# Decoder block on one core: the order of the two norms of a tile, the place of the Wo split, and the form of DVE's high parts

## What was changed

In the finish pass DVE makes norm(i+1) before last(i); POOL's root, which both need, follows the same order, and the counts waited for follow it. In the attend pass one block of Wo is loaded and split per batch in batches 0 to 7 (load issued at head 2, split at head 6), with none ahead of the first batch. DVE's high parts are made by a tensor_scalar (times 1.0) that also accumulates a sum that nobody reads, in place of a copy; each waits for the one before it. The high part of head 2 moves from ACT to DVE (ACT has 2 of 8 heads, DVE 4; heads 3 and 7 have none). POOL waits for its preceding low part only before a Wo split.

```diff
--- before.py
+++ after.py
@@ -1070,11 +1070,11 @@
     TURN_AT = 18
     RECIP_AT = 20
     FULL = (3, 7)
-    HI_ACT = (1, 2, 4)
+    HI_ACT = (1, 4)
     HI_DVE = tuple(h for h in range(KV) if h not in HI_ACT + FULL)
     LO_POOL = tuple(h for h in range(KV) if h not in FULL)
     NE, NHI, NLO, NO = 4, 3, 3, 3
-    W_FIRST = 2
+    W_LOAD_AT, W_SPLIT_AT = 2, 6
 
     def upto(heads, g):
 
@@ -1091,6 +1091,7 @@
         wo_raw = [m.sb(f"wo_raw{i}", [P, D], F32) for i in range(2)]
         o_ab = [m.sb(f"o_ab{i}", [VW, 2, T], F32) for i in range(NO)]
         n_max = m.sb("n_max", [S, 2, REP, 4], F32)
+        e_sum = m.sb("e_sum", [KN, 1], F32)
         nm_hi = m.sb("nm_hi", [H, S], F32R)
         nm_lo = m.sb("nm_lo", [H, S], F32R)
         den = [m.sb(f"den{i}", [P, S], F32) for i in range(2)]
@@ -1186,14 +1187,12 @@
             for half in range(2):
                 fetch_qk(0, half)
             fetch_v(0)
-            for k in range(W_FIRST):
-                load_w(k)
             fetch_qk(1, 0)
             put_max(0)
             for n in range(B):
                 for h in range(KV):
-                    if n == 0 and W_FIRST + h < KV:
-                        load_w(W_FIRST + h)
+                    if h == W_LOAD_AT and n < KV:
+                        load_w(n)
                     if h == 0 and n + 1 < B:
                         fetch_qk(n + 1, 1)
                     if h == KV // 2 and n + 2 < B:
@@ -1225,19 +1224,16 @@
                                         ALU.subtract).then_inc(wo_lo_done, 1)
                 pool.wait_ge(wo_lo_done, k + 1)
 
-            for k in range(W_FIRST):
-                split_w(k)
             for g in range(KV * B):
-                if W_FIRST <= g < KV:
-                    split_w(g)
+                if g % KV == W_SPLIT_AT and g // KV < KV:
+                    pool.wait_ge(lo_pool, upto(LO_POOL, g - 1))
+                    split_w(g // KV)
                 if g % KV in LO_POOL:
                     await_hi(pool, g)
                     if g >= NLO:
                         pool.wait_ge(pv, g - NLO + 1)
                     nc.gpsimd.tensor_tensor(e_lo[g % NLO][:], e[g % NE][:], e_hi[g % NHI][:].bitcast(F32),
                                             ALU.subtract).then_inc(lo_pool, 1)
-                    if g < KV:
-                        pool.wait_ge(lo_pool, upto(LO_POOL, g))
 
         @block.scalar
         def _(act):
@@ -1287,8 +1281,8 @@
                         split_hi(g - 1)
                     if t == 1 and g - LAG - 1 >= 0:
                         take(g - LAG - 1)
-                    if t == 2 and n == 0 and W_FIRST + h < KV:
-                        split_w(W_FIRST + h)
+                    if x == KT * W_SPLIT_AT + 2 and n < KV:
+                        split_w(n)
                     if x == TURN_AT + 1 and n + 1 < B:
                         max_hi(n + 1)
             for g in range(KV * B - LAG - 1, KV * B):
@@ -1313,7 +1307,10 @@
                 dve.wait_ge(exped, KT * (g + 1))
                 if g >= NHI:
                     dve.wait_ge(pv, g - NHI + 1)
-                nc.vector.tensor_copy(e_hi[g % NHI][:], e[g % NE][:]).then_inc(hi_dve, 1)
+                if g > HI_DVE[0]:
+                    dve.wait_ge(hi_dve, upto(HI_DVE, g) - 1)
+                nc.vector.tensor_scalar(e_hi[g % NHI][:], e[g % NE][:], 1.0, None, ALU.mult, ALU.add,
+                                        accum_out=e_sum[:]).then_inc(hi_dve, 1)
 
             def invert(c):
                 for i in range(NO):
@@ -1516,11 +1513,13 @@
 
             split_lo(0)
             split_lo(1)
+            root(0)
             for i in range(NTILE):
-                root(2 * i)
                 if i + 2 < NTILE:
                     split_lo(i + 2)
                 root(2 * i + 1)
+                if i + 1 < NTILE:
+                    root(2 * i + 2)
 
         @block.scalar
         def _(act):
@@ -1566,7 +1565,7 @@
                 nc.vector.tensor_tensor(own[:], p_y[i % 2][:], own[:], ALU.add).then_inc(added, 1)
                 dve.drain()
                 layer_norm(nc, dve, own[:], stats, mv, var_eps, rstd, own[:], ready, rooted,
-                           2 * i + 1).then_inc(y2_done, 1)
+                           max(2 * i, 1)).then_inc(y2_done, 1)
 
             def last(i):
                 own = fin[i % 2]
@@ -1576,14 +1575,16 @@
                 nc.vector.tensor_tensor(own[:], lin[:], y2[i % 3][:], ALU.add).then_inc(fin_added, 1)
                 dve.drain()
                 layer_norm(nc, dve, own[:], stats, mv, var_eps, rstd, own[:], ready, rooted,
-                           2 * i + 2).then_inc(fin_done, 1)
+                           min(2 * i + 3, 2 * NTILE)).then_inc(fin_done, 1)
 
             quotients(0)
             quotients(1)
+            norm(0)
             for i in range(NTILE):
-                norm(i)
                 if i + 2 < NTILE:
                     quotients(i + 2)
+                if i + 1 < NTILE:
+                    norm(i + 1)
                 last(i)
 
         @block.tensor
```

## The computation

```python
x = layernorm(x + mlp(x))          # silu(x Wg), half of it zeroed per row, times (x Wu), then Wd
x = layernorm(x + cross_attention(x, ctx))   # 32 heads of 32, 8 kv heads, softmax, then @ Wo
x = layernorm(x + (x.astype(bf16) @ dequantized_w3.T.astype(bf16)).astype(f32))
```

## Baseline

| | |
|---|---|
| time, median of 3 runs | 2794.39 us (2790.82 to 2797.74) |
| profiled execution: its time, its span | 2799.27 us, 2797.5 us |
| mean granted TensorE clock | 0.939 |
| busy: PE / DVE / ACT / POOL | 2484.3 (89%) / 1264.6 (45%) / 1026.5 (37%) / 1310.1 (47%) us |
| attend pass | about 1990 to 2480 us of the span |
| finish pass | about 2480 us to the end |

### Its profile

How to read it: one execution, slowest core, us unless ns; L and a number is a source line. 1 busy time by engine, 2 the same in 40 slices (tenths; PEclk the granted TensorE clock), 3 DMA queues, 4 the chain that set the end, 5 groups by cost and what they waited for, 6 DMA issues and landing times. The chain is left out here.

```text
span 2797.5 us, 32188 instructions
## 1 busy us (share of the span) xinstructions
PE 2484.3 (89%) x12640; PEld 2133.6 (76%) x12640; DVE 1264.6 (45%) x1574; ACT 1026.5 (37%) x1507; POOL 1310.1 (47%) x595
## 2 busy tenths in 40 slices
PE   7999699999999999999999997599669899968886
PEld 7999699888998889988899886589446666536564
DVE  4852007830068300683006830643348888724543
ACT  2112236332363323633236331211147677721111
POOL 5433345845458454583545832300257667631110
PEclk9999899999999999999999998699679999979998
DMA  5554422324223232232422323664546666564451
GB/s 195 179 187 156 158 99 105 106 95 135 98 98 113 95 129 103 100 110 93 137 102 98 113 81 128 177 193 116 143 123 167 166 159 163 136 153 121 129 134 38
DMA packets 228521, 359.10 MB, mean 128 GB/s; under 512 B 107184, under 2 KB 163504, under 8 KB 227664
## 3 DMA queue, kind: packets, MB, share of 16 engines
q1 hardware_dynamic: 228368, 357.02, 42.1%
HBM read 277.57 MB, written 78.70 MB: 127 GB/s over the span
## 5 line engine op out<-in xcount | busy, mean ns | idle before, releaser
L689 POOL TENSOR_TENSOR gp_w_lo<-gp_raw,gp_w_hi 128x1024 fp32r<-128x1024 f32 (+2 forms) x268 | 642.2, 2398 | 605.3 <-ACT gp_w_hi L596 604.9
L58 PE MATMUL gp_acc<-gp_x_hi,gp_w_hi 128*128 128x448 f32 x1376 | 512.7, 373 | 25.5 <-POOL gp_w_lo L689 19.2
L59 PE MATMUL gp_acc<-gp_x_lo,gp_w_hi 128*128 128x448 f32 x1376 | 504.4, 367 | 0.0
L60 PE MATMUL gp_acc<-gp_x_hi,gp_w_lo 128*128 128x448 f32 x1376 | 503.7, 366 | 0.0
L1237 POOL TENSOR_TENSOR ap_e_lo<-ap_e,ap_e_hi 125x1344 fp32r<-125x1344 f32 x96 | 294.0, 3069 | 147.3 <-ACT ap_e_hi L1265 72.0
L596 ACT CAST gp_w_hi<-gp_raw 128x1024 fp32r<-128x1024 f32 (+2 forms) x268 | 273.2, 1022 | 215.3 <-PE gp_acc L60 156.3
L58 PEld LDWEIGHTS gp_acc<-gp_x_hi,gp_w_hi 128*128 128x128 f32 x1376 | 259.8, 189 | 47.3 <-issue 19.4
L58 PE MATMUL gp_acc<-gp_h_hi,gp_w_hi 128*128 128x448 f32 (+1 forms) x704 | 272.9, 388 | 21.2 <-POOL gp_w_lo L689 15.9
L1304 DVE TENSOR_REDUCE ap_n_max<-ap_p_s 112x2 f32<-112x750 f32 x256 | 236.7, 938 | 95.5 <-PE ap_p_s L1359 94.3
L334 DVE TENSOR_REDUCE gp_sel_unit<-gp_keys 112x4 f32<-112x2048 f32 x4 | 9.1, 2286 | 591.1 <-ACT gp_keys L609 591.1
L60 PEld LDWEIGHTS gp_acc<-gp_x_hi,gp_w_lo 128*128 128x128 f32 x1376 | 259.7, 189 | 20.8
(11 more groups left out here) (153 smaller groups left out, 4626.1 us busy)
## 6 DMA issues: line engine op xcount, KB each, us to landing
gp_raw<-in_w_gu SPq DMA_DIRECT2D x172, 512.0 KB, 3.2
gp_raw<-in_w_d SPq DMA_DIRECT2D x80, 512.0 KB, 3.3
cp_c_raw<-in_ctx_t SPq DMA_DIRECT2D x32, 750.0 KB, 6.6
q_scratch<-qp_q_out SPq DMA_DIRECT2D x64, 224.0 KB, 2.6
ap_qs<-q_scratch SPq DMA_DIRECT2D x32, 448.0 KB, 5.9
o_scratch<-ap_o_ab SPq DMA_DIRECT2D x64, 224.0 KB
ap_vs<-v_scratch SPq DMA_DIRECT2D x16, 773.4 KB
k_scratch<-cp_k_out SPq DMA_DIRECT2D x16, 752.0 KB
```

The source lines that it names most:

```text
L58: nc.tensor.matmul(out, wh, xh, start=first, stop=False)
L59: nc.tensor.matmul(out, wh, xl, start=False, stop=False)
L60: return nc.tensor.matmul(out, wl, xh, start=False, stop=last)
L689: last = nc.gpsimd.tensor_tensor(o, i, hi.bitcast(F32), ALU.subtract)
```

## Timing with the edit

Faster: a run takes 3.5% less time than it did.

The changed kernel takes 2695.89 us (median, 2689.56 to 2700.66) against 2792.61 us: ratio 0.9652, 95% interval 0.9625 to 0.968, so 97 us are gained. The profiled execution after has a span of 2687.8 us, 109.7 us under that of before; it is the shortest of its four executions (2689.56 us), and the one of before (2799.27 us) was 6.7 us above its median, so the two traces overstate the gain by some 13 us.

What follows compares the result with a forecast made beforehand. The finish pass was taken as bound by a loop per tile through DVE's norms and TensorE, the attend pass's batch 0 by waits for Wo. Gains of 62 + 26 - 3 = 85 us gave 2709 us, range 2690 to 2730.

Steps and rivals of the forecast that it cites:

- The first norm of the next tile leaves TensorE's path: Finish pass: the norm, some 4.6 us, starts about 10.3 us before the turn; the 3.83 us wait and slow stretch should go.
- The forecast of 15.3 us as TensorE's own work: Finish pass: TensorE alone needs 48 x 0.228 + 0.87 + 3.48 = 15.3 us per tile, against 20.55 us.
- The wait that the prediction gives, 3.83 us: Finish pass: TensorE stands 3.83 us before each tile's turn, awaiting DVE's first norm, and is slow behind it.
- 62 us for this pass, cut from 68 for late loads of the quotients: Finish pass: 13 tiles save up to 68 us; 62 counted, as quotients' loads have about 7 us instead of 16.
- 26 us for the first batch of the attend pass: Attend pass, batch 0: ACT's 65.9 us wait for Wo and TensorE's 30.5 us behind it leave the path; 26 us counted.
- 3 us given back by Wo loads that compete with those of Q and K: Attend pass: Wo loads compete with loads of Q and K in eight batches, costing 3 us.
- Nothing for the high parts: Attend pass: high parts' form and moved head put at nothing; TensorE's long waits are for the exponential, held behind Wo on ACT.

## Afterwards

### Why the prediction was right, and where its terms were off

The direction and the size held: 85 us were forecast, and 97 us measured. The main cause is the order of the two norms in the finish pass, alone worth 71.7 us (2730.77 us against 2802.45 us, ratio 0.9732, 0.9704 to 0.976); the second is the move of the Wo split out of the first batch, worth 38.6 us on top of it (2692.18 us with both and the high parts as before). Against them stand some 11 us that the new high parts cost. That 85 came so near to 97 is in part luck: two terms were too low by 10 and 13 us, and the cost of 11 us, which the forecast had at nothing, made up for half of that.

- *The first norm of the next tile leaves TensorE's path.* Right. TensorE stood before each turn because DVE finished the last norm of the tile first; now the norm is ready 5.5 us early, and a tile takes 15.26 us where it took 20.55. The forecast of 15.3 us as TensorE's own work (48 matmuls at 0.228 us, a turn of 0.87, a product of 3.48) was met. The wait that the prediction gives, 3.83 us, is that of the weight loads; the matmuls of the turn waited 3.41 us. The gain per tile is more than the wait: of the 5.29 us that a tile lost, 1.88 are the slow stretch behind the wait, and the granted clock in the middle of the pass went from 0.91 to 1.00.
- *62 us for this pass, cut from 68 for late loads of the quotients.* Too low: 71.7 us with this part alone, 73.7 by the traces. No late load shows (with this part alone TensorE is busy for 40.00 of 40 us in the middle of the pass), and 12 us come from the end, where the last tile's norm no longer waits behind another; I had counted that tile like the others, at 5.2.
- *26 us for the first batch of the attend pass.* Too low: the first batch fell from 62.9 to 25.2 us and began 4.7 us earlier. I took the 30.5 us in which TensorE waited for ACT and held back a part; but TensorE lost 31.5 us of idle time there, its matmuls took 6.2 us less (clock 0.67, before 0.58), and the start no longer waits for two Wo blocks. Measured by itself, with the high parts as before, the move of Wo took the time from 2730.77 to 2692.18 us, 38.6 us; with the new high parts in both it was worth 31 (ratio 0.9762 against 0.9651).
- *3 us given back by Wo loads that compete with those of Q and K.* Not shown. With six of the eight loads left out the kernel kept its ratio (0.9649 against 0.9651). These runs would not resolve 3 us, since each ratio is known to some 5 to 7 us; they show that these loads are not what makes the later batches long.
- *Nothing for the high parts.* This step failed: TensorE's long waits were for the exponential, but the effect came by another road. With the high parts put back as before, the ratio to the kernel before is 0.9611 (0.9582 to 0.9639) against 0.9651 (0.9632 to 0.967) for the whole change, about 11 us; the intervals overlap by a little. It is two effects. Head 2 on DVE costs: with a plain copy in both, 0.9678 (0.9658 to 0.9698) against 0.9611, about 19 us, which is clear of the noise. The sum form gives back about 8 us of that (2704.75 against 2712.91 us).

The cost of head 2 on DVE lies in the later batches of the attend pass. The 14 of them took 367.7, 372.6 and 376.8 us in the three traces with that head on ACT, 379.6 to 392.2 in the four with it on DVE in the sum form, and 395.0 with it on DVE as a copy. It goes with TensorE's waits for K (2100 to 2400 us): 16.2 to 18.3 us in all, 21.0 to 25.4, and 29.6. After one of 2.23 us in the changed kernel the granted clock was 0.50 for some microseconds, the lower of its two levels, and that batch took 29.2 us, not 25.3. The Trainium skill, in "TensorE: Matmul & The Clock Gate", section "HAM oscillation — how this bites in real kernels", describes a kernel whose wait for a transfer in each tile brings the clock down again each time; some batches here agree (clock 0.88 over the one of 29.2 us), others do not (1.00 over one of 26.5 us with a wait of 2.55 us). Why the waits for K get longer with head 2 on DVE was not tried and stays open, and so does what decides whether the clock falls behind one.

The three differences, -71.7 - 38.6 + 11 = -99 us, lead step by step from the kernel before to the changed one, so their sum has to come near the -97 that were measured on two occasions; it is no separate proof of any of them.

DVE's durations of one high part (ns, least/median/most) fit the gain of the sum form over the copy: the copy with head 2 on DVE, then the changed kernel.

```profile
L1309 DVE CAST ap_e_hi<-ap_e x64: 849/2472/3708, 2010.4 to 2444.2; 125x1344 fp32r<-125x1344 f32 x64
```

```profile
L1312 DVE TENSOR_SCALAR_CACHE_REDUCE ap_e_hi<-ap_e x64: 1542/1552/1555, 2009.3 to 2427.2; 125x1344 fp32r<-125x1344 f32 x64
```

The copy can be the faster of the two (849 ns), and is mostly far slower (2472 in the median); the sum form takes the same time always. The Trainium skill, in "SBUF — State Buffer", section "Who interferes with whom", says that a copy may take a pair of ports that DVE shares with GpSimd and then one of them blocks for the other's whole instruction, and that a tensor_scalar that also writes its accumulator does not. The trace agrees: POOL's low parts take about 3.06 us, and the copies spread from 849 ns to past that. No run takes POOL's work away, so that this blocking makes the copies slow is read from the spread and not tested.

### What to carry to other kernels

Where two dependent chains share an engine, put the link that the bottleneck engine waits for ahead of the one that only ends in a store; look for it where the chain of waits passes through work of the tile that is already done. Work that is needed only passes later does not belong on an engine's queue in front of the first batch, where its transfer stops everything behind it. Price a wait of the matmul engine with the slow stretch behind it, and measure a rider on a good change (here the high parts, with the moved head) by itself: it can cost about a tenth of the gain and stay unseen.

### What the runs showed of the hardware

After a wait of 2.23 us for K the granted clock went from 1.00 to 0.50 for some microseconds here, while in the same trace it stayed at 1.00 after one of 2.55 us; an undisturbed batch, at clock 1.00, took 25.3 us. The accumulating form of a 125x1344 high part took 1.54 to 1.56 us in all 64, beside POOL's low parts of 3.06 us, plus 0.08 us to read the accumulator; the copy took 0.85 to 3.71 us, 2.47 in the median.
